# Attention values with V stationary on two column halves, and probabilities divided before they are transposed

## What was changed

V becomes the stationary operand and the transposed probabilities move: one head of a pair writes partitions 0 to 63 of the bank, the other 64 to 127, so that the values come out transposed. VectorE divides the probabilities by their sums before the transposes, instead of the values after them. The output transposes are dropped, and ScalarE copies the values into `oT` once a pair. `probT` has four buffers instead of two.

```diff
-            def values(h, b):
+            def values(g, b):
+                n = b * PAIRS + g
+                pe.wait_ge(pt_copied, 2 * n + 2)
...
+                wait(pe, o_copied, n)
-                pt, o = probT[:, h % 2, :], (h % 4) * DH
-                out0 = bank_pv[:, o:o + DH]
-                out1 = bank_pv[:, 4 * DH + o:4 * DH + o + DH]
-                nc.tensor.matmul(out0, pt[:, 0:P], val[:, 0, :], start=True, stop=True)
-                nc.tensor.matmul(out1, pt[:, P:2 * P], val[:, 0, :], start=True, stop=False)
-                nc.tensor.matmul(out1, pt[:, 2 * P:3 * P], val[:, 1, :], start=False, stop=True).then_inc(pv_done, 1)
+                first, second = (probT[:, (2 * g + j) % 4, :] for j in range(2))
+                low, high = bank_pv[0:DH, 0:S], bank_pv[DH:P, 0:S]
+                nc.tensor.matmul(low, val[:, 0, :], first[:, 0:S], start=True, stop=False)
+                nc.tensor.matmul(high, val[:, 0, :], second[:, 0:S], start=True, stop=False)
+                nc.tensor.matmul(low[:, P:S], val[:, 1, :], first[:, S:S + P], start=False, stop=True)
+                nc.tensor.matmul(high[:, P:S], val[:, 1, :], second[:, S:S + P], start=False,
+                                 stop=True).then_inc(pv_done, 1)
-            def o_transposes(g, bo, b, has):
...
             def copy_o(g, b, has):
-                copy_m(f"OT{g}", b, has,
-                       oT[:, 2 * g:2 * g + 2, :].rearrange("p j (t s) -> p (j t) s", t=T)).then_inc(m_free, 1)
+                act.wait_ge(pv_done, b * PAIRS + g + 1)
+                if g == 0 and has["moe"]:
+                    act.wait_ge(m_full, m_use("WO", b, has) + 1)
+                nc.scalar.activation(oT[:, g, :].rearrange("p (t s) -> p t s", t=T),
+                                     each_reversed(bank_pv[:, 0:S]),
+                                     ACT.Copy).then_inc(o_copied, 1)
...
-            def normalise_values(g, b):
-                dve.wait_ge(pv_done, b * HEADS + 4 * g + 4)
-                V.reciprocal(r_sum[:], s_sum[:, :, 4 * g:4 * g + 4]).then_inc(sum_ready, 1)
-                dve.wait_ge(sum_ready, b * GROUPS + g + 1)
-                V.tensor_tensor(on[:, g % 2].rearrange("p t (h d) -> p t h d", h=4),
-                                bank_pv[:].rearrange("p (t h d) -> p t h d", t=T, h=4),
-                                r_sum[:, :, :, None].broadcast_to([P, T, 4, DH]), ALU.mult).then_inc(on_ready, 1)
+            def invert_sums(h, b):
+                dve.wait_ge(e_ready, b * HEADS + h + 1)
+                V.reciprocal(r_sum[:, h % 4, :], s_sum[:, :, h]).then_inc(sum_ready, 1)
+            def normalise(h, b):
+                dve.wait_ge(sum_ready, b * HEADS + h + 1)
+                for t, (at, w) in enumerate(((SB0, P), (SB1, S))):
+                    i = V.tensor_scalar(prob[:, h % 4, at:at + w], prob[:, h % 4, at:at + w],
+                                        r_sum[:, h % 4, t:t + 1], None, ALU.mult)
+                i.then_inc(p_ready, 1)
...
                     ahead = h + LEAD
+                    if att and ahead - 1 < HEADS:
+                        invert_sums(ahead - 1, b)
...
                     if att and ahead < HEADS:
                         score_min(ahead, b)
...
+                    if att and ahead - 1 < HEADS:
+                        normalise(ahead - 1, b)
```

More of the change, by code:

```diff
@@ L55 @@
 REL = S + P
-M_ALL = [("QP2", "att"), ("QP3", "att"), ("XT", "pre"), ("Q0", "pre"), ("OT3", "moe"), ("Q1", "pre"), ("WO", "moe"),
-         ("Q2", "pre"), ("QP4", "att"), ("QP5", "att"), ("Q3", "pre"), ("KV", "pre"), ("OT0", "att"), ("QP6", "att"),
-         ("QP7", "att"), ("OT1", "att"), ("QP0", "pre"), ("KT", "pre"), ("QP1", "pre"), ("OT2", "att")]
+M_ALL = [("QP2", "att"), ("QP3", "att"), ("XT", "pre"), ("Q0", "pre"), ("WO", "moe"), ("Q1", "pre"), ("Q2", "pre"),
+         ("QP4", "att"), ("QP5", "att"), ("Q3", "pre"), ("KV", "pre"), ("QP6", "att"), ("QP7", "att"), ("QP0", "pre"),
+         ("KT", "pre"), ("QP1", "pre")]
 Q_AT = {1: 0, 2: 1, 3: 2, 5: 3}
@@ L121, in each_reversed @@
 def each_reversed(ap):
-    return bass.AP(ap.tensor, ap.offset + P - 1, [list(ap.ap[0]), [P, 4], [-1, P]])
+    return bass.AP(ap.tensor, ap.offset + P - 1, [list(ap.ap[0]), [P, ap.free_size() // P], [-1, P]])
 def wait(eng, sem, value):
@@ L197, in build @@
         s_min, s_sum = sb("s_min", [P, 4, T]), sb("s_sum", [P, T, HEADS])
-        probT = sb("probT", [P, 2, 3 * P])
-        r_sum = sb("r_sum", [P, T, 4])
-        on = sb("on", [P, 2, T, 4 * DH])
+        probT = sb("probT", [P, 4, 3 * P])
+        r_sum = sb("r_sum", [P, 4, T])
         oT = sb("oT", [P, PAIRS, S])
@@ L223, in build @@
         stage_head = later[:, 0:HEAD]
-        cond_rep = on[0:DH].rearrange("p a t d -> p (a t d)").rearrange("p (b n) -> p b n", b=B)
+        cond_rep = probT[0:DH].rearrange("p a s -> p (a s)")[:, 4 * P:4 * P + B * P].rearrange("p (b n) -> p b n", b=B)
         stage = [hid[:, 0:PIECE], hid[:, PIECE:2 * PIECE]]
@@ L291, in build @@
         batch_bias, mask_ready, half_bias = sem("batch_bias"), sem("mask_ready"), sem("half_bias")
-        s_full, s_read, p_ready = sem("s_full"), sem("s_read"), sem("p_ready")
-        pt_full, pt_copied, pv_done, on_ready = sem("pt_full"), sem("pt_copied"), sem("pv_done"), sem("on_ready")
+        s_full, s_read, e_ready, p_ready = sem("s_full"), sem("s_read"), sem("e_ready"), sem("p_ready")
+        pt_full, pt_copied, pv_done, o_copied = sem("pt_full"), sem("pt_copied"), sem("pv_done"), sem("o_copied")
         yn_ready = sem("yn_ready")
@@ L396, in p_transposes @@
                 nc.tensor.transpose(bank_pt[:, 2 * P:3 * P], p[:, SB1 + P:SB1 + 2 * P], ident).then_inc(pt_full, 1)
-            def values(h, b):
-                n = b * HEADS + h
-                pe.wait_ge(pt_copied, n + 1)
-                if h == 0:
+            def values(g, b):
+                n = b * PAIRS + g
+                pe.wait_ge(pt_copied, 2 * n + 2)
+                if g == 0:
                     pe.wait_ge(val_ready, b + 1)
-                if h % 4 == 0:
-                    wait(pe, on_ready, b * GROUPS + h // 4)
-                pt, o = probT[:, h % 2, :], (h % 4) * DH
-                out0 = bank_pv[:, o:o + DH]
-                out1 = bank_pv[:, 4 * DH + o:4 * DH + o + DH]
-                nc.tensor.matmul(out0, pt[:, 0:P], val[:, 0, :], start=True, stop=True)
-                nc.tensor.matmul(out1, pt[:, P:2 * P], val[:, 0, :], start=True, stop=False)
-                nc.tensor.matmul(out1, pt[:, 2 * P:3 * P], val[:, 1, :], start=False, stop=True).then_inc(pv_done, 1)
-            def o_transposes(g, bo, b, has):
[L414 to L420, removed]
+                wait(pe, o_copied, n)
[6 more added lines that the diff above has]
+                                 stop=True).then_inc(pv_done, 1)
             def out_projection(b, has):
                 take_m("WO", b, has)
+                pe.wait_ge(o_copied, b * PAIRS)
                 for t in range(T):
@@ L541, in turn @@
                     if moe and h == 2:
-                        o_transposes(3, m, b, has)
-                    if moe and h == 3:
                         out_projection(b, has)
@@ L563, in turn @@
                     if moe and h == 0:
-                        values(HEADS - 1, m)
+                        values(PAIRS - 1, m)
                     if moe and 6 < h < 6 + X0:
@@ L581, in turn @@
                         expert_down(h - 7, m)
-                    if att and h == 1:
-                        values(h - 1, b)
                     if pre and h in Q_AT:
@@ L588, in turn @@
                     if att and h == 6:
-                        values(h - 1, b)
+                        values(h // 2 - 1, b)
                     if moe and h == 6:
@@ L593, in turn @@
                         gate_up(0, m)
[L594 to L597, removed]
+                    if att and h >= 2 and h % 2 == 0 and h != 6:
+                        values(h // 2 - 1, b)
             def hidden_transposes(layer):
@@ L672, in copy_m @@
                 wait(act, m_full, u + 1)
-                src = each_reversed(bank_m[:]) if name[0:2] in ("QP", "OT") else bank_m[:, 0:dst.free_size()]
+                src = each_reversed(bank_m[:]) if name[0:2] == "QP" else bank_m[:, 0:dst.free_size()]
                 if scale is None:
@@ L724, in exps @@
                                              bias=s_min[:, h % 4, t:t + 1], accum_out=s_sum[:, t, h:h + 1])
-                i.then_inc(p_ready, 1)
+                i.then_inc(e_ready, 1)
             def copy_pt(h, b):
@@ L729, in copy_pt @@
                 act.wait_ge(pt_full, n + 1)
-                wait(act, pv_done, n - 1)
-                nc.scalar.activation(probT[:, h % 2, :], bank_pt[:, 0:3 * P], ACT.Copy).then_inc(pt_copied, 1)
+                wait(act, pv_done, n // 2 - 1)
+                nc.scalar.activation(probT[:, h % 4, :], bank_pt[:, 0:3 * P], ACT.Copy).then_inc(pt_copied, 1)
             def gate_act(k, m):
```

(25 more changed lines are left out.)

## The program it belongs to

```python
q = l2norm(q) * q_scale
k = l2norm(k) * k_scale
sim = jnp.einsum('bhid,bjd->bhij', q, k) * SCALE
...
attn = jax.nn.softmax(sim, axis=-1)
out = jnp.einsum('bhij,bjd->bhid', attn, v)
out = out.transpose(0, 2, 1, 3).reshape(b, n, HEADS * DIM_HEAD)
return ln(out @ Wout, g_out)
```

## Baseline

| what | before |
|---|---|
| time, median of 3 runs | 658.35 us (656.43 to 658.93) |
| the profiled execution: time, span | 659.42 us, 657.3 us |
| TensorE busy | 579.8 us, 88% |
| VectorE busy | 432.1 us, 66% |
| ScalarE busy | 349.0 us, 53% |
| GpSimd busy | 335.0 us, 51% |
| granted TensorE clock, mean | 0.966 of 2.4 GHz |
| division of the values (L1005), VectorE | 32 x 0.69 us |
| reciprocals of the sums (L1003), VectorE | 0.19 us each |

### Its profile

The page is one execution under the profiler, slowest core; times in us unless marked ns, Lnnn a source line. Parts: engine busy times, 40 slices in busy tenths (PEclk is TensorE's granted clock), DMA queues, the critical chain, the costliest instruction groups (busy, mean ns, idle before and its releaser), DMA issues.

```text
span 657.3 us, 13520 instructions
## 1 busy us (share of the span) xinstructions
PE 579.8 (88%) x4580; PEld 551.6 (84%) x4580; DVE 432.1 (66%) x1713; ACT 349.0 (53%) x991; POOL 335.0 (51%) x412
## 2 busy tenths in 40 slices
PE   1628939899999999999999999999999999997974
PEld 1327828799999999999999899999999999996964
DVE  5475433277766786778667876777777776764852
ACT  2114847666755666556756675566556655521210
POOL 2479899748454674558364926493639500000011
PEclk9999987999999999999999999999999999996977
DMA  6070020100000000000000000000000000000000
GB/s 181 13 277 1 21 71 27 34 1 1 2 1 2 2 10 1 1 2 1 9 2 1 1 11 1 1 1 10 1 1 2 9 2 1 1 9 0 1 9 8
DMA packets 9075, 12.04 MB, mean 18 GB/s; under 512 B 664, under 2 KB 7080, under 8 KB 8880
## 3 DMA queue, kind: packets, MB, share of 16 engines
q1 hardware_dynamic: 9008, 11.19, 5.4%
HBM read 10.11 MB, written 1.07 MB: 17 GB/s over the span
## 4 chain that ended last, share of the span: by engine, by line
PE 50%; DVE 17%; POOL 17%; issue 8%; ACT 7%; DMA 1%; DVEq 0%; POOLq 0%; ACTq 0%; SPq 0%
POOL rn L847 7%; PE bank_m L426 4%; PE bank_d L500 4%; DVE hid L1162 4%; PE bank_d L525 3%; PE bank_pv L411 2%; PE bank_pv L410 2%; PE bank_s L385 2%; POOL bias_b L265 2%; PE bank_pv L409 2%; PE bank_g L357 2%; PE bank_s L386 2%; PE bank_m L372 2%; PE bank_g L359 2%; PE bank_g L358 2%
## 5 line engine op out<-in xcount | busy, mean ns | idle before, releaser
L723 ACT ACTIVATE prob<-prob,s_min 128x129 f32<-128x129 f32 (+1 forms) x256 | 114.1, 448 | 64.6 <-DVE s_min L995 64.6
L265 POOL TENSOR_TENSOR bias_b<-bias_all,mask_row 128x257 f32<-128x257 f32 x120 | 85.1, 709 | 64.4 <-DVE mask_row L1040 64.4
L995 DVE CUSTOM_DVE_ANT_0 prob<-bank_s,bias_b 128x129 f32<-128x129 f32 (+1 forms) x256 | 81.0, 354 | 13.0 <-issue 12.8
L385 PE MATMUL bank_s<-kT_hi,qT 128*128 128x130 f32 (+1 forms) x256 | 76.6, 324 | 6.2 <-DVE s_min L995 3.6
L847 POOL TENSOR_TENSOR rn<-ss,minus_half 128x35 f32<-128x35 f32 x8 | 47.8, 5981 | 59.6 <-DVE ss L1067 59.6
L500 PE MATMUL bank_d<-down,hid 128*128 128x128 f32 x576 | 76.8, 276 | 1.2 <-DVE acc L1185 1.0
L732 ACT ACTIVATE probT<-bank_pt 128x384 f32<-128x384 f32 x128 | 62.1, 485 | 26.1 <-PE bank_pt L396 26.1
L386 PE MATMUL bank_s<-kT_lo,qT 128*128 128x130 f32 (+1 forms) x256 | 72.9, 285 | 0.0
L500 PEld LDWEIGHTS bank_d<-down,hid 128*128 128x128 f32 x576 | 70.0, 192 | 2.5 <-DVE acc L1185 2.5
L1162 DVE SCALAR_TENSOR_TENSOR hid<-act_g,bank_g 128x512 f32<-128x512 f32 x72 | 49.1, 682 | 27.8 <-ACT act_g L742 27.1
L1171 DVE TENSOR_TENSOR hid<-hid,bank_u 128x512 f32<-128x512 f32 x96 | 63.8, 665 | 3.3
(11 more groups left out here) (185 smaller groups left out, 1685.4 us busy)
## 6 DMA issues: line engine op xcount, KB each, us to landing
hid<-in_split SPq DMA_DIRECT2D x9, 295.0 KB, 2.8
bias_all<-bias_by_distance SPq DMA_DIRECT2D x4, 512.0 KB, 5.9
down<-in_down SPq DMA_DIRECT2D x1, 1984.0 KB, 12.1
out<-norm SPq DMA_DIRECT2D x8, 128.0 KB, 1.8
x_sb<-in_x SPq DMA_DIRECT2D x1, 896.0 KB, 9.4
bias_b<-in_split SPq DMA_DIRECT2D x1, 584.0 KB, 5.0
oT<-in_rows SPq DMA_DIRECT2D x1, 384.0 KB, 5.4
oT<-in_rows SPq DMA_DIRECT2D x1, 320.0 KB, 4.2
```

The costliest lines, as they stand in the source:

```text
L265: engine.tensor_tensor(bias_b[:, h, SB1:SB1 + S + 1], bias_all[:, h, :], mask_row[:, SB1:SB1 + S + 1], ALU.add)
L385: nc.tensor.matmul(dst, q[:, t * P:(t + 1) * P], kT_hi[:, at:at + w], start=True, stop=False)
L723: i = nc.scalar.activation(p[:, at:at + w], p[:, at:at + w], ACT.Exp, scale=-1.0, bias=s_min[:, h % 4, t:t + 1], accum_out=s_sum[:, t, h:h ...
L995: i = V.tensor_tensor_reduce(out=prob[:, h % 4, at:at + w], in0=bank_s[h % 2][:, at:at + w], in1=bias_b[:, h, at:at + w], scale=1.0, scala ...
```

## Expected

TensorE was taken to set the pace in mid-turn, closely followed by VectorE. Of up to 49 us saved on TensorE, 6 us were let reach the end: 658 - 6 = 652 us, 8 times in 10 between 628 and 682.

## Timing with the edit

The edit cost 8.9% of the run time.

The kernel became slower: 716.61 us, median of 4 runs (715.36 to 718.75), against 658.5 us for the kernel before in the same comparison (4 runs). The ratio is 1.0893, 95% interval 1.0858 to 1.0927. The forecast was 652 us, between 628 and 682.

The account below looks back on a forecast made before the run.

Parts of the forecast that it names:

- TensorE's products: Values and output transposes on TensorE: up to 49 us less, 35 us from the pairs and 14 us from the transposes.
- eaten by VectorE: Slots 7 to 15: VectorE becomes the limit, so only 6 us of TensorE's 49 us reach the end.
- work that goes (14 us): Output transposes on TensorE: 32 groups of four records at 0.11 us each disappear, saving 14 us.
- VectorE has room: Slots 0 to 6 of a turn: VectorE is not the limit there, so TensorE's gain shows; 6 us allowed overall.
- about 92 us more work on VectorE: Division on VectorE: 120 us for 128 heads less 28 us for the old division, on top of 432 us.
- the two scalings of a head: Division on VectorE: scalings of 128 and 256 columns, counted at 0.75 us per head beside a 0.19 us reciprocal.
- the way to the slower side: Scalings collide with GpSimd's bias additions, 1.4 us each pair; VectorE paces nine slots, about 680 us; no separate chance.
- 0.55 us for each of 64 pairs of heads: Value products on TensorE: with both column halves at once a pair takes about 0.65 us, not 1.2; 35 us saved.

## Looking back

### Why the prediction was wrong

**The main cause.** The change puts two waits for VectorE in TensorE's way, and both were measured by taking them out. The output projection moved one slot ahead of the slot in which VectorE fetches it, so that the shared bank `bank_m` stays full and TensorE stands up to 3.5 us a turn (17.8 us in six turns, and a spell at half clock behind each): with the projection put back in its old slot alone the kernel took 682.4 us instead of 716.6 (ratio to before 1.0333 instead of 1.0893, 37 us). The division of the probabilities on VectorE cost about as much: without it, and with the projection back, the kernel took 647.8 us (0.9797), so that the division was worth 5.4%, 35 us; without it and with the early projection it took 673.5 us (1.0196). What remains of the change, the values on two column halves without the output transposes and without the old division, is a gain of 2.0%, about 13 us. From the kernel before, these steps are -13 us, +35 us for the division and +37 us for the early projection; they lie on one path, so that they add up to the measured loss of 58 us by construction. In another order the shares differ, since scalings stand ahead of the fetch: the division is worth 46 us while the projection is early, and the early projection 26 us without the division.

The prediction's sum was -49 us for TensorE's products, 43 us of it eaten by VectorE, and nothing else. Against these three terms stand -13, +35 and +37 us. The price of the division, 43 us, was thus near in size, in part by luck, since it came about in another way than was thought (below). What failed is the missing term, the early projection, and the size of TensorE's gain.

**Not seen: the projection's move.** The prediction said nothing of it. It took the removed output transposes as work that goes (14 us); with them went the line that kept the projection in slot 3, and its place in the order of the bank. That step had no term in the sum. In slots 0 to 6, the very slots in which the prediction saw room, a turn took 37.0 us instead of 31.8, and 31.7 us with the projection put back.

**"VectorE has room" was the wrong test for the division.** The prediction expected about 92 us more work on VectorE, and its busy time rose by 85.7 us. The terms behind that were larger: the two scalings of a head were counted at 0.75 us and took 0.95 us (121.6 us of busy time over 128 heads), and with 20.1 us of reciprocals less 28.3 us of the old division that is 113 us; records of consecutive instructions overlap a little, so that the busy time as a whole rose by less. The prediction let this work cost only where VectorE becomes the limit by its amount, in slots 7 to 15. VectorE is 73% busy after the change, so not full, and yet its share of the chain of work that ended last rose from 17% to 30%. Part of the cost is its place: the scalings stood ahead of the experts' sums, which free a bank for TensorE, and moving them behind these sums gave back 11 us (ratio 1.0167 instead of 1.0333); the scalings also got shorter there (the two records of a pair 0.95 instead of 1.02 us together), so that the 11 us are not the place's alone. The other 24 us of the 35 were not split further.

**The collisions were forecast as the way to the slower side, and they are there.** A pair of scalings takes 0.55 us with GpSimd quiet and up to 2.3 us beside its instructions. The Trainium skill (SBUF — State Buffer, Who interferes with whom) says that a `tensor_scalar` can enter a mode with two ports, and that VectorE in such a mode and GpSimd shut each other out of a shared pair of ports; the trace agrees in these times, but does not show the mode. The prediction suspected the bias additions. With these cut to two columns the kernel took 666.2 us against 682.4, but the two records of a pair fell only from 1.02 to 0.88 us together; in the turn that was read, the long pairs that were left fell beside GpSimd's products for Q. The time given for this case, 680 us, is near what the kernel takes with the projection back, in part by luck: it stood on 1.4 us for every pair, and the mean is 0.95 us.

**TensorE's gain was smaller.** The prediction counted up to 49 us: 0.55 us for each of 64 pairs of heads and 14 us for the transposes. The halves overlap as hoped, with starts within 0.01 us of each other, and a record of 256 columns costs 0.22 us as estimated. A pair still fell only from 1.18 to 0.90 us instead of to 0.65: 0.10 us more pass ahead of the first product on the halves, 0.05 us on that product, and 0.09 us behind the last. Over 64 pairs 0.28 us make 18 us, not 35, and the transposes had cost 11.5 us, not 14. Together that is about 30 us, and with the division and the early projection taken out TensorE's busy time fell by 28.7 us (579.8 to 551.1). Only 13 us of it reach the end; part of the rest turns up as longer waits for VectorE (for the gate products 13.2 us in all instead of 5.8).

**The clock adds to some of the waits.** Behind TensorE's waits of 2.0 and 3.5 us the granted clock was 0.57 and 0.61 of 2.4 GHz for about 3.8 us, so mostly 1.2 GHz, and a stretch of products that took 1.08 us at the full clock took 1.60. The kernel before, with its short waits, held 1.00 through its whole turns. This was not in the prediction, and what it cost in the changed kernel was not measured by itself. Whole turns of one run, with and without such a spell, tell how small its price can be: with the projection back and the division out 67.3 and 66.7 us, with the projection back and GpSimd's small additions 70.0 us both times.

### What to carry to other kernels

When a step is removed, follow what the removal moves: a shared buffer that is filled one slot earlier but emptied in the old slot blocks every user behind it, and the engine that fills it stands still. Work that is added to an engine that is not full is priced by what stands behind it in that engine's order; put it behind whatever releases the busiest engine. Look at every instruction of the other engine that runs beside it, not only at the one that the same event starts.

### What the hardware showed that I had not expected

Two f32 products on the two column halves of the array start within 0.01 us of each other and stream together, but going over to the halves and back cost 0.10 and 0.09 us a pair, and the first product on the halves 0.05 us more than the second.

The collision is not with every GpSimd instruction. The inverse root over 128x35 elements, 5.98 us long, ran beside a pair of scalings that began 2.04 us into it and took 0.55 us, as with GpSimd quiet, and so in six turns of the run. Beside the additions and products, 0.4 to 1.3 us long, most pairs took between 0.76 and 2.32 us. The Trainium skill (SBUF — State Buffer, Who interferes with whom) speaks of a lock for the whole instruction; for this long one the trace shows none.
